# Node rows of the message phase in three bf16 parts instead of fp32, with bf16 one-hots

### Which function is being tuned?

```python
x = _layernorm(x + L0(x, ...))        # L0 ends: segment_sum(h[src] * alpha) + bias
# second layer, L1:
xn = node @ Wn
f = ssp(edge @ We1 + be1); f = f @ We2 + be2
msg = xn[edge_index[1]] * f
agg = segment_sum(msg, edge_index[0])
...
```

### What was edited?

`xn` holds three bf16 parts of each row instead of one fp32 row, and the one-hots are bf16; each step takes three accumulating bf16 products in place of one fp32 product. ScalarE still copies the product out of PSUM, now as the high part; VectorE subtracts it from the PSUM value, and GpSimd makes the middle part and the low part. The first layer's bias is added to `x_sb` by GpSimd ahead of the stage instead of by VectorE in it. GpSimd clears the accumulator in the same loop. Some semaphores of later layers are merged with the same counts.

```diff
@@ -295,9 +295,10 @@
         deg_t = part([P, SG, P])
         hot_copy = part([P, P], BF16)
         group_hot = part([P, SG, NB])
-        xn = part([P, NB + 1, D])
+        xn_words = part([P, (NB + 1) * 3 * D // 2])
+        xn = xn_words.bitcast(BF16).rearrange("p (b k d) -> p b k d", k=3, d=D)
         local_in = [part([1, LT * GRP * P], BF16) for _ in range(2)]
-        hot_n = [part([P, GRP * P]) for _ in range(HN)]
+        hot_n = [part([P, GRP * P], BF16) for _ in range(HN)]
         third_buf = [part([P, GRP * P]) for _ in range(2)]
         nmagn = [part([P, GRP * P]) for _ in range(2)]
         nplus = [part([P, GRP * P]) for _ in range(2)]
...
@@ -963,23 +965,30 @@
             gat_over()
             t = own(e.tensor_scalar(inv_den[:, :], acc[:, 0:NB, D], 1e-16, None, ALU.add))
             after(t)
-            own(e.reciprocal(inv_den[:, :], inv_den[:, :]))
-            for t in range(NS + 3):
+            t = own(e.reciprocal(inv_den[:, :], inv_den[:, :]))
+            after(t)
+            for t in range(NS + 10):
+                n = t - 9
+                if 0 <= n < NS:
+                    b0, b1 = span(n)
+                    e.wait_ge(n1_high, n + 1)
+                    if n > 1:
+                        e.wait_ge(n1_rows, n - 1)
+                    e.tensor_tensor(xb[n % 2][:, 0:b1 - b0, :],
+                                    bank[6 + n % 2][:, 0:width(n)].rearrange("p (b d) -> p b d", d=D),
+                                    xn[:, b0:b1, 0, :], ALU.subtract).then_inc(n1_rest, 1)
                 n = t - 2
                 if 0 <= n < NS:
                     shift_of(n, roots_made)
                 n = t
                 if n < NS:
                     b0, b1 = span(n)
-                    q = own(e.tensor_tensor(xb[n % 2][:, 0:b1 - b0, :], x_sb[:, b0:b1, :],
-                                            rows["L0_gnn_bias"][:, :].unsqueeze(1).to_broadcast([P, b1 - b0, D]),
-                                            ALU.add))
-                    after(q)
+                    e.wait_ge(n1_biased, n + 1)
                     if n >= 4:
                         e.wait_ge(n1_x, n - 3)
                     for k, b in enumerate(SETS[n]):
                         i = e.scalar_tensor_tensor(res[n % 4][:, k, :], acc[:, b, 0:D], inv_den[:, b:b + 1],
-                                                   xb[n % 2][:, k, :], ALU.mult, ALU.add)
+                                                   x_sb[:, b, :], ALU.mult, ALU.add)
                     i.then_inc(n1_res, 1)
                     e.wait_ge(n1_res, n + 1)
                     stats_of(n, means_made)
...
@@ -1334,8 +1343,8 @@
                 if 0 <= n < NS:
                     b0, b1 = span(n)
                     e.wait_ge(n1_done, n + 1)
-                    e.copy(xn[:, b0:b1, :],
-                           bank[6 + n % 2][:, 0:width(n)].rearrange("p (b d) -> p b d", d=D)).then_inc(n1_rows, 1)
+                    e.copy(xn[:, b0:b1, 0, :],
+                           bank[6 + n % 2][:, 0:width(n)].rearrange("p (b d) -> p b d", d=D)).then_inc(n1_high, 1)
                 n = t - 6
                 if 0 <= n < NS:
                     keep(n, xt, bank[4 + n % 2], n1_turned, n1_done, n1_kept)
...
@@ -1667,7 +1676,7 @@
                 if 0 <= n < NS:
                     e.wait_ge(n1_kept, n + 1)
                     if n > 1:
-                        e.wait_ge(n1_rows, n - 1)
+                        e.wait_ge(n1_rest, n - 1)
                     times(n, bank[6 + n % 2], xt, mats["L1_gnn_Wn"], n1_done)
                 n = t - 5
                 if 0 <= n < NS:
...
@@ -1698,8 +1707,10 @@
                     e.wait_ge(m_made, n - 3)
                 for s in range(GRP):
                     b = e.snap(blocks[(n * GRP + s) % 16], min_val=0, max_val=NB)
-                    ins = e.matmul(spread_bank(n)[:, s * P:(s + 1) * P], hot_n[n % HN][:, s * P:(s + 1) * P],
-                                   xn[:, bass.ds(b, 1), :].rearrange("p o d -> p (o d)"), start=True, stop=True)
+                    for k in range(3):
+                        ins = e.matmul(spread_bank(n)[:, s * P:(s + 1) * P], hot_n[n % HN][:, s * P:(s + 1) * P],
+                                       xn[:, bass.ds(b, 1), k, :].rearrange("p o d -> p (o d)"),
+                                       start=(k == 0), stop=(k == 2))
                 ins.then_inc(m_spread, 1)
 
             def set_turn(n, bk, src, turned):
...
@@ -1840,9 +1851,26 @@
 
             for n in range(NS):
                 b0, b1 = span(n)
-                e.wait_ge(n1_res, n + 1)
-                e.memset(acc[:, b0:b1, 0:D], 0.0).then_inc(acc_zeroed, 1)
-            e.memset(xn[:, NB, :], 0.0).then_inc(acc_zeroed, 1)
+                e.tensor_tensor(x_sb[:, b0:b1, :], x_sb[:, b0:b1, :],
+                                rows["L0_gnn_bias"][:, :].unsqueeze(1).to_broadcast([P, b1 - b0, D]), ALU.add
+                                ).then_inc(n1_biased, 1)
+            e.wait_ge(summed, STEPS)
+            e.wait_ge(win_taken, 8)
+            e.memset(xn[:, NB, :, :], 0.0).then_inc(acc_zeroed, 1)
+            for t in range(NS + 2):
+                n = t - 2
+                if n >= 0:
+                    b0, b1 = span(n)
+                    e.wait_ge(n1_rest, n + 1)
+                    e.tensor_copy(xn[:, b0:b1, 1, :], xb[n % 2][:, 0:b1 - b0, :]).then_inc(n1_mid, 1)
+                    e.wait_ge(n1_mid, n + 1)
+                    e.tensor_tensor(xn[:, b0:b1, 2, :], xb[n % 2][:, 0:b1 - b0, :], xn[:, b0:b1, 1, :], ALU.subtract
+                                    ).then_inc(n1_rows, 1)
+                n = t
+                if n < NS:
+                    b0, b1 = span(n)
+                    e.wait_ge(n1_res, n + 1)
+                    e.memset(acc[:, b0:b1, 0:D], 0.0).then_inc(acc_zeroed, 1)
 
 
             def plain_layer(table, which, base):
```

More of the change, by code:

```diff
@@ L365, in build_program @@
         acc_zeroed = sem("acc_zeroed")
-        n1_res, n1_x, n1_turned, n1_kept, n1_done, n1_rows = (
-            sem("n1_" + n) for n in ("res", "x", "turned", "kept", "done", "rows"))
-        (n2_turned, n2_kept, n2_first, n2_log, n2_plus, n2_second, n2_res, n2_taken, n2_x, n2_xturned,
+        n1_biased, n1_res, n1_x, n1_turned, n1_kept, n1_done, n1_high, n1_rest, n1_mid, n1_rows = (
+            sem("n1_" + n) for n in ("biased", "res", "x", "turned", "kept", "done", "high", "rest", "mid", "rows"))
+        (n2_kept, n2_first, n2_log, n2_plus, n2_second, n2_res, n2_x, n2_xturned,
          n2_xkept, n2_third, n2_rows) = (
-            sem("n2_" + n) for n in ("turned", "kept", "first", "log", "plus", "second", "res", "taken",
+            sem("n2_" + n) for n in ("kept", "first", "log", "plus", "second", "res",
                                      "x", "xturned", "xkept", "third", "rows"))
         table_out, shifted = sem("table_out"), sem("shifted")
+        sums_taken, sums_turned = sem("sums_taken"), sem("sums_turned")
         plain_hot, plain_product, plain_summed = sem("plain_hot"), sem("plain_product"), sem("plain_summed")
         n3_x, n3_acc = sem("n3_x"), sem("n3_acc")
-        n4_turned, n4_kept, n4_first, n4_relu, n4_second, n4_res, n4_taken, n4_x = (
-            sem("n4_" + n) for n in ("turned", "kept", "first", "relu", "second", "res", "taken", "x"))
+        n4_kept, n4_first, n4_relu, n4_second, n4_res, n4_x = (
+            sem("n4_" + n) for n in ("kept", "first", "relu", "second", "res", "x"))
         out_written = sem("out_written")
@@ L1380, in row_of, with set_taken @@
                 return src[:, bass.ds(b, 1), 0:D].rearrange("p o d -> p (o d)")
-            def set_taken(n, which, base, free, taken):
+            def set_taken(n, which, base, free):
                 blocks = blocks_of(which, n)
@@ L1388, in set_taken @@
                     ins = e.copy(res[n % 4][:, k, :], row_of(acc, b))
-                ins.then_inc(taken, 1)
+                ins.then_inc(sums_taken, 1)
             def normed(n, k, to):
@@ L1395, in set_keep @@
             def set_keep(n, buf, bk, turned, used, kept):
-                e.wait_ge(turned, n + 1)
+                e.wait_ge(*turned)
                 if n > 1:
@@ L1402, in scalar @@
                 for n in due(t, 8):
-                    set_keep(n, third_buf, bank[5], n2_xturned, n2_third, n2_xkept)
+                    set_keep(n, third_buf, bank[5], (n2_xturned, n + 1), n2_third, n2_xkept)
                 for n in due(t, 6):
@@ L1418, in scalar @@
                 for n in due(t, 2):
-                    set_keep(n, xt, bank[n % 2], n2_turned, n2_first, n2_kept)
+                    set_keep(n, xt, bank[n % 2], (sums_turned, n + 1), n2_first, n2_kept)
                 for n in due(t, 1):
-                    set_taken(n, 1, 0, (n2_x, 2 * (n - 3)), n2_taken)
+                    set_taken(n, 1, 0, (n2_x, 2 * (n - 3)))
             for t in range(TICKS + AFTER):
@@ L1454, in scalar @@
                 for n in due(t, 2):
```

(12 more changed lines are left out.)

### What does the profiler show before the change?

One profiled execution on the slowest core, in us unless ns is written; L12 is line 12 of the kernel. 1 busy time (PEld: TensorE's weight loads), 2 busy tenths in 40 slices (PEclk: granted clock), 3 DMA queues, 4 the chain that ended last, 5 costly groups with the idle time before them and its releaser, 6 DMA issues.

```text
span 5018.0 us, 57142 instructions
## 1 busy us (share of the span) xinstructions
PE 2734.1 (54%) x14121; PEld 2232.0 (44%) x14121; DVE 2635.6 (53%) x7265; ACT 1428.7 (28%) x4291; POOL 3512.1 (70%) x3833
## 2 busy tenths in 40 slices
PE   2777777778588864444444434444444344444444
PEld 2566666666466643433333333333333333333333
DVE  6898888888665653433334343333333333333333
ACT  3896666666576730100000100000000000000000
POOL 1777777777255567777777667777777677777776
PEclk8999999989777765555555555555555555555555
DMA  6777766676277742222222112222222122222221
GB/s 120 199 171 165 168 154 166 160 166 162 62 239 231 244 134 55 55 57 55 57 55 57 47 50 57 55 57 55 57 55 57 50 55 55 55 55 57 55 57 49
DMA packets 433201, 490.37 MB, mean 98 GB/s; under 512 B 88331, under 2 KB 335327, under 8 KB 432870
## 3 DMA queue, kind: packets, MB, share of 16 engines
q0 software_dynamic: 131904, 288.49, 22.2%
q1 hardware_dynamic: 296424, 194.27, 14.7%
q10 hardware_dynamic: 4542, 3.90, 0.3%
HBM read 359.63 MB, written 126.70 MB: 97 GB/s over the span
## 4 chain that ended last, share of the span: by engine, by line
PE 34%; DVE 28%; issue 18%; POOL 7%; DVEq 6%; ACT 3%; DMA 2%; ACTq 0%; SPq 0%; POOLq 0%
PE bank L1775 24%; DVE acc L996 14%; POOL arena L1796 7%; DVE arena L1036 5%; PE bank L1701 4%; DVEq L771 3%; DVEq L768 2%; DVE acc L882 2%; DMA arena<-local_rows 1%; PE bank L1688 1%; PE bank L1626 1%; DVE arena L462 1%; PE bank L1608 1%; DVE arena L461 1%; ACT arena L1153 1%
## 5 line engine op out<-in xcount | busy, mean ns | idle before, releaser
L1775 PE MATMUL bank<-arena 128*128 128x128 f32 x4992 | 1238.5, 428 | 1758.4 <-DVE arena L1036 1499.5
L1796 POOL DMA_INDIRECT arena<-node_table,pick x1664 | 1578.6, 949 | 552.6 <-issue 506.7
L1775 PEld LDWEIGHTS bank<-arena 128*128 128x128 f32 x4992 | 1079.5, 319 | 1946.9 <-DVE arena L1036 1670.7
L996 DVE TENSOR_TENSOR acc<-acc,bank 128x128 f32 x2496 | 720.6, 289 | 1930.1 <-PE bank L1775 1636.9
L1796 POOL DMA_INDIRECT arena<-gat_table,pick x832 | 868.2, 1044 | 316.6 <-issue 248.1
L1796 POOL DMA_INDIRECT arena<-message_table,pick x832 | 794.0, 954 | 255.8 <-issue 252.6
L1036 DVE TENSOR_TENSOR arena<-iota_free,local 128x512 f32<-128x512 f32 x624 | 430.0, 689 | 0.7
L1369 ACT ACTIVATE rstd<-moments,eps_col 128x4 f32<-128x4 f32 (+2 forms) x39 | 11.6, 297 | 1348.4 <-DVE moments L1015 1348.4
L1388 ACT COPY arena<-acc 128x128 f32 x98 | 22.1, 294 | 1252.2 <-DVE acc L996 1252.2
L1701 PE MATMUL bank<-arena 128*128 x1664 | 320.0, 353 | 56.9 <-DVE arena L1120 47.3
L1701 PEld LDWEIGHTS bank<-arena 128*128 128x128 f32 x1664 | 274.1, 250 | 120.7 <-issue 120.7
(11 more groups left out here) (271 smaller groups left out, 3686.0 us busy)
## 6 DMA issues: line engine op xcount, KB each, us to landing
message_table<-arena POOLq DMA_DIRECT2D x208, 256.0 KB, 3.5
filter_table<-arena SPq DMA_DIRECT2D x196, 256.0 KB
arena<-filter_table SPq DMA_DIRECT2D x624, 64.0 KB
xt<-edge_cols SPq DMA_DIRECT2D x131, 256.0 KB
arena<-local_rows SPq DMA_DIRECT2D x208, 128.0 KB
arena<-node_table,pick POOLq DMA_INDIRECT x1664
arena<-edge_cols SPq DMA_DIRECT2D x65, 256.0 KB
arena<-gat_table,pick POOLq DMA_INDIRECT x832
```

The lines of the kernel that those rows point to most:

```text
L996: e.tensor_tensor(a, a, bank[6 + t % 2][:, s * P:(s + 1) * P], ALU.add).then_inc(sums, 1)
L1775: ins = e.matmul(bank[6 + n % 2][:, s * P:(s + 1) * P], hot[n % 2][:, s, :], gathered[:, slot(n, s), 0:D], start=True, stop=True)
L1796: e.indirect_dma_start(out=dst, out_offset=None, in_=table, in_offset=bass.IndirectOffsetOnAxis(ap=index, axis=0)).then_inc(done, 16)
```

### How fast was the old version?

| | |
|---|---|
| time, median of 3 (lowest to highest) | 5043.14 us (5039.27 to 5052.75) |
| profiled execution: time, span | 5019.79 us, 5018.0 us |
| busy, share of span | POOL 70%, PE 54%, DVE 53%, ACT 28% |
| granted TensorE clock, mean | 0.652 |
| first message of VectorE to last (L1112) | 1353.7 to 1813.3 us |
| mean granted clock and DMA share, 1450 to 1500 us | 0.86, 0.80 |
| the same, 1700 to 1750 us | 0.81, 0.82 |
| loads of `local_rows`, issue to landing, min/median/max | 2.3/3.5/11.9 us |

### What happened to the run time?

The kernel now needs 1.4% more time.

The changed kernel takes 5109.84 us (median of 6 runs, 5102.67 to 5112.76), the kernel before 5041.15 us (median of 6): a ratio of 1.0138, 95% interval 1.0119 to 1.0156, so 1.4% slower.

The account below looks back on a forecast made before the run. TensorE was taken to bound the message phase at half clock; at full clock ScalarE, DMA queues and the load of places; GpSimd's gathers the later layers. 5043 - 56 + 10 = 4997 us, 8 times in 10 between 4965 and 5035.

Parts of the forecast that it names:

- The three later layers, bound by GpSimd's gathers, stay.: Three layers after the first: their time, set by GpSimd's gathers, was to stay unchanged.
- 208 x 0.27 = 56 us gained: Message phase: 208 ticks, each falling from 2.22 us to 1.95 on average, were to gain 56 us.
- The price of the products: Message phase, TensorE: a tick's four steps in bf16 were to take 1.5 us at half clock, 0.8 at full.
- my tick: Message phase: TensorE needs 2.05 us a tick at half clock, 1.2 at full; 1.95 us taken as average.
- "10 us" lost before the phase: Ahead of message phase: 3 us from VectorE's subtraction and GpSimd's passes, 3 from GpSimd's pace, 4 from later loads of places.
- ScalarE as full as VectorE in the layer-norm stage: Layer-norm stage: taking the bias off VectorE was to gain nothing, ScalarE being as full.
- The slower side: Message phase: twelve weight loads don't hide, a bf16 pair costs 0.2 us, about 5090 us; chance of slower 0.09.

Follow-up runs that it names:

- second profile of the kernel before: The kernel before, unchanged, profiled again as the reference of all profiles: 5037.57 us, ratio 0.9994 (profile span 5037.2 us; the first profile's 5018.0).

### Why was the prediction wrong?

I forecast 4997 us and measured 5110, on the wrong side. The main cause is that GpSimd's gathers in the later layers became dearer, 955 ns instead of 944 with more of them over 1 us, once GpSimd made both the middle and the low parts: about 50 us. The message phase, where I forecast a gain of 56 us, gained nothing, and 19 us went ahead of it. A tick below is four steps of 128 edges; the phase has 208.

- **"The three later layers, bound by GpSimd's gathers, stay."** This step failed, and it is the main cause of the slowdown. These layers are paced by GpSimd's gathers, so every ns of a gather counts 2496 times. With the middle and low parts made on GpSimd, the median gather takes 955 ns instead of 944 from the first one at 66 us on, and more of them last over 1 us (162 against 86); busy time of the later gathers is 2431.9 against 2382.0 us, which is 50 of the 71 us between the two profiles. Of these 50, 27.5 are the 11 ns and the rest the long gathers, nearly all of which (154 of 162) began while VectorE ran a comparison with two SBUF inputs; in the changed kernel 229 gathers of any length began so, in the second profile of the kernel before 100. The number of long ones also differs between kernels whose gathers take 944 ns, by up to 28 us in busy time (2372.6 to 2400.6), so that the 22 us are the less certain part. Shown by experiment: with the bias on VectorE in both, moving the two steps from GpSimd to VectorE took the kernel from 5106.3 to 5062.0 us and the gathers back to 944 ns. With either step alone on GpSimd it was 5064.8 and 5062.3 us, gathers at 944 and 945. That neither alone is enough is shown; why instructions that run in 33 us in the middle should make gathers before them dearer is not. The number of GpSimd's instructions (4348 and 4361 in the kernels with dear gathers, up to 4335 in the others) and how they are laid out were not told apart from their kinds.
- **"208 x 0.27 = 56 us gained" in the message phase.** This step failed. The phase took 468.9 us against 467.2: nothing. The price of the products was right: twelve bf16 products took 1.39 us at the half clock, where I estimated 1.5 from eight fp32 records at 2.01. Two things behind it were wrong. First, I took the clock as it was, swinging with a mean of 0.76; with the bf16 products it was 0.50 to 0.53, in every kernel that had them, with or without GpSimd's arithmetic. At 1.93 us against 2.55 the new tick wins at the half clock, but against the old full-clock tick of 1.46 it loses. TensorE was busy for 85% of the phase before and 90% after, so the clock was lower where the engine was busier, and it was still 0.50 with a third of the products left out. The Trainium skill, in "TensorE: Matmul & The Clock Gate", Part 1, says that the clock has two levels and follows how busy the engine has been. The two levels are what the trace shows; that more activity brings the higher one is not. What holds it low wasn't found. Second, my tick took no account of every fourth one: after the load of block registers TensorE is idle for 0.8 us and its twelve products take 1.8 us, so four ticks take 3 x 1.93 + 3.14 = 8.93 us, 2.23 a tick, not 2.05. And with two products instead of three, 90 us of TensorE's busy time less, the phase fell by only 44 us, to 424.6, so that even a better price would not have come through whole: the loop of the load of places took 2.06 us a tick in the stretch where it was seen as the chain.
- **"10 us" lost before the phase.** This term failed too; it was 19. I saw the loads of places move behind GpSimd's last part (they did, from 1339 to 1368 us), and the stage lost 9.1 us, near my 10, but by luck: with the bias on VectorE in both kernels the three parts cost it 16.2 us, and taking the bias out, for which I had put nothing, gave 7.1 of them back. What I missed lies ahead of the stage. The bias on GpSimd, which I took for free, runs while VectorE finishes the first layer, and held a VectorE instruction of 128x16 for 10.87 us. With the bias alone moved, VectorE's comparison of 0.69 us lasted 15.60 beside 15.52 us of additions, the first layer ended 10.1 us later, the stage gained 5.4, and the kernel took 5046.2 against 5038.9 us. The Trainium skill, in "SBUF — State Buffer", section "SBUF: two separate sides", calls the port pair that VectorE and GpSimd share an exclusive lock, and says that a VectorE operation with two SBUF inputs contends with a GpSimd operation that reads SBUF. The trace agrees: both held instructions have two SBUF inputs. The same section says that whichever starts first gets the pair for its whole instruction. Here VectorE's comparison began 0.39 us ahead of the first addition, and twelve of GpSimd's additions in a row passed before it ended.
- **ScalarE as full as VectorE in the layer-norm stage, so that taking the bias out gains nothing.** This failed as well: with the bias alone moved, the stage gained 5.4 us, in the changed kernel 7.1. That the move as a whole gained nothing is due to the lockout, which took 10.1 and 7.9 us.

The slower side was named (weight loads that don't hide, 5090 us), and that it lies near the measured time is luck: twelve weight loads and products took 1.39 us at the half clock, 0.12 a pair and not 0.2.

### What carries over to other kernels?

Arithmetic put on GpSimd is not free because GpSimd waits: here a VectorE instruction with two SBUF inputs did not end until the last of GpSimd's thirteen had begun. Where the same GpSimd issues the gathers that pace the kernel, compare the median of a gather in the two traces before anything else. A product that is cheaper at each level of TensorE's clock brings nothing if the level falls; look for the slowest recurring tick and for the next loop behind the engine (here a load issued every fourth tick) before multiplying a saving by the number of ticks.

### What did the hardware show that I had not expected?

- A change of GpSimd's instructions in one short stage changed the cost of all its indirect DMA instructions, 944 to 955 ns, also of those that ran before it.
- The run of thirteen GpSimd additions held one VectorE instruction for 10.87 us, and for 15.60 us with the bias alone moved; both ended only when the thirteenth had begun.
- Beside single instructions of GpSimd the wait was short. In the layer-norm stage of the changed kernel six of VectorE's 49 scaled sums (two SBUF inputs and a column, 128x128) took 0.70 or 1.25 us instead of 0.35, each beside a conversion of 0.74 us or a subtraction of 1.09 us.
- Gathers over 1 us are not tied to the change alone: between 57 and 145 of 2496 in the kernels at 944 or 945 ns, 155 to 314 at 955. They go with VectorE's comparison of two SBUF inputs: 47 of 57 and 72 of 86 began during one in the kernel before, 154 of 162 in the changed kernel, 308 of 314 with two products. In the changed kernel's timeline a gather beside VectorE's comparison took 1.45 us instead of 0.95:

```profile
4025.97 0.69 DVE L1045 TENSOR_TENSOR arena<-iota_free,local 128x512 f32<-128x512 f32 x1
4026.03 1.45 POOL L1807 DMA_INDIRECT arena<-node_table,pick  x1 [13.57 <-DMA node_table<-x_sb]
...
4029.60 0.95 POOL L1807 DMA_INDIRECT arena<-node_table,pick  x1 [0.30 <-issue]
```

- The mean granted clock over the message phase was 0.50 to 0.53 in each of the six bf16 kernels (TensorE busy for about 90% of it with three products, 78% with two), and 0.75 to 0.77 in the five profiles of fp32 ones.
